# Where two stores of a four-layer graph network stand in the DMA queues

**Trace summary.** The page is one execution under the profiler, slowest core; times in us unless marked ns, Lnnn a source line. Parts: engine busy times, 40 slices in busy tenths (PEclk is TensorE's granted clock), DMA queues, the critical chain, the costliest instruction groups (busy, mean ns, idle before and its releaser), DMA issues. The chain is left out here.

```text
span 2752.2 us, 57824 instructions
## 1 busy us (share of the span) xinstructions
PE 2129.2 (77%) x13342; PEld 1722.1 (63%) x13342; DVE 2055.0 (75%) x5000; ACT 1742.0 (63%) x4659; POOL 1421.1 (52%) x1878
## 2 busy tenths in 40 slices
PE   1689999999678888846667663888888888898454
PEld 0689999999668888835666652555555555554333
DVE  6579999999747777658999993677777777776332
ACT  0355665666468888746666643788777777786332
POOL 0566667675465545037777755755444544410122
PEclk9999999999979999968988985999999999999555
DMA  0456666666558888737878873554444444442998
GB/s 15 109 155 178 191 186 184 192 178 183 178 159 255 264 265 265 236 116 213 248 241 240 244 228 121 151 147 140 138 139 139 140 139 138 139 130 88 386 409 333
DMA packets 495817, 522.88 MB, mean 190 GB/s; under 512 B 56056, under 2 KB 410880, under 8 KB 495680
## 3 DMA queue, kind: packets, MB, share of 16 engines
q1 hardware_dynamic: 457264, 430.58, 48.9%
q0 software_dynamic: 38416, 90.78, 12.6%
HBM read 339.91 MB, written 181.24 MB: 189 GB/s over the span
## 5 line engine op out<-in xcount | busy, mean ns | idle before, releaser
L864 POOL DMA_INDIRECT wide<-x_w,src_at x392 | 380.2, 970 | 173.2 <-issue 83.9
L796 PE MATMUL psum<-wide,sel 128*128 128x128 f32 x2352 | 428.8, 292 | 22.4 <-POOL sel L766 10.2
L796 PEld LDWEIGHTS psum<-wide,sel 128*128 128x128 f32 x2352 | 358.4, 208 | 28.0 <-issue 17.8
L795 PE MATMUL psum<-w_all,nhT 128*128 128x128 f32 x1568 | 313.4, 282 | 62.6 <-DMA wide<-rows_later 46.6
L795 PEld LDWEIGHTS psum<-w_all,nhT 128*128 128x128 f32 x1568 | 242.6, 195 | 74.5 <-issue 33.3
L1172 DVE TENSOR_TENSOR wide<-psum,wide 128x512 f32<-128x512 f32 x294 | 201.5, 685 | 67.4 <-PE psum L796 66.9
L766 POOL TENSOR_SCALAR sel<-ids,rel_now 128x128 f32<-128x128 f32 x392 | 232.3, 605 | 20.1 <-POOL rel_now L760 10.1
L1406 POOL DMA_INDIRECT wide<-x_w,src_at x196 | 196.6, 1003 | 84.6 <-issue 44.8
L864 POOL DMA_INDIRECT wide<-in_x,src_at x196 | 190.1, 970 | 86.8 <-issue 46.1
L1406 POOL DMA_INDIRECT wide<-x_w,dst_at x196 | 197.7, 1009 | 64.4 <-issue 62.9
L834 DVE BATCH_NORM_STATS2 o_st<-wide 128x6 f32<-128x256 f32 x588 | 205.7, 413 | 0.5 <-DVE wide L1172 0.3
(11 more groups left out here) (180 smaller groups left out, 5714.4 us busy)
## 6 DMA issues: line engine op xcount, KB each, us to landing
wide<-x_w SPq DMA_DIRECT2D x196, 520.0 KB, 11.8
x_w<-wide SPq DMA_DIRECT2D x147, 520.0 KB, 3.1
wide<-rows_later SPq DMA_DIRECT2D x1176, 64.0 KB
rows_later<-wide SPq DMA_DIRECT2D x147, 256.0 KB, 3.4
wide<-rows_first SPq DMA_DIRECT2D x392, 64.5 KB
wide<-in_x SPq DMA_DIRECT2D x49, 512.0 KB
newT<-wide SPq DMA_DIRECT2D x49, 512.0 KB, 3.2
wide<-newT SPq DMA_DIRECT2D x49, 512.0 KB, 11.6
```

Source lines behind the costliest of these rows:

```text
L795: pe.matmul(o, nhT[:, c, j * P:(j + 1) * P], node_w, start=True, stop=False)
L796: mm = pe.matmul(o, sel[:, c, j, :], win[:, i.phase, c * J + j, 0:D], start=node_w is None, stop=True)
L864: pool.indirect_dma_start(gx_[:, e.phase, k, :], None, x_in, bass.IndirectOffsetOnAxis(src_at[:, a, k:k + 1], 0)).then_inc(ga[a], 16)
```

**Timings so far.**

- median of 3 runs (lowest to highest): 2756.97 us (2755.84 to 2763.09)
- the profiled execution: its time, its span: 2753.69 us, 2752.2 us

**Task.**

```
h = relu(layernorm(x));  x = x + L0(h)   # 8 relations: a weight for each, mean over each relation's edges; root; bias
h = relu(layernorm(x));  x = x + L1(h)   # h @ self_weight + sums of h[src] @ (2 bases, coefficients by edge type)
h = relu(layernorm(x));  x = x + L2(h)   # tensor product with 9 edge attributes, summed by destination
h = relu(layernorm(x));  x = x + L3(h)   # the gated layer, below

# L3
att = sigmoid(h[src] @ W_att[:d] + h[dst] @ W_att[d:] + b_att)
messages = (h[src] @ W_msg + b_msg) * att
agg = segment_sum(messages, dst)
gi = agg @ W_ih.T + b_ih;  gh = h @ W_hh.T + b_hh
r, z = sigmoid(i_r + h_r), sigmoid(i_z + h_z);  n = tanh(i_n + r * h_n)
h_new = (1 - z) * n + z * h
out = gamma * (h_new - mean(h_new, 0)) * rsqrt(var(h_new, 0) + eps) + beta
```

**Change tried.** Two stores move.

In the gated layer, the store of the new states of step i is issued by SP in step i+1, after that step's loads of nodes and rows and its store of messages, instead of at the end of step i. In the second layer (kind 1), the store of results leaves the SP queue, where it stood between the loads of rows and the store of messages, and is issued from GpSimd's queue at the end of GpSimd's step. The first and third layers stay as they are.

```diff
@@ fused, pool_program
+                    def store(i):
+                        wait_apart(pool, s["o_sh"], i.value + 1)
+                        pool.dma_start(row_tile(x_out, i), res[:, i.phase]).then_inc(st[i.phase], 16)
+
                     def body(i):
...
                             selections(pool, sel_made, s["ndone"], i.plus(1), 1, copied, fresh)
+                        if kind == 1 and i.at_least(1):
+                            store(i.plus(-1))
                     steps(body)(pool)
+                    if kind == 1:
+                        store(number(LAST))
@@ fused, sp_program
                             load_rows(sp, s["ndone"], ms, wl, i.plus(AHEAD), row_w)
-                        if i.at_least(1):
+                        if kind != 1 and i.at_least(1):
                             store(i.plus(-1))
                         if has(i, LEAD):
                             store_messages(sp, s["msg"], ms, i.plus(LEAD), row_w)
                     steps(body)(sp)
-                    store(number(LAST))
+                    if kind != 1:
+                        store(number(LAST))
@@ gated_layer, sp_program
+                    def store_new(i):
+                        wait_apart(sp, s["new"], i.value * 2 + 2)
+                        sp.dma_start(newT[:, bass.ds(i.value * (NT * P), NT * P)],
+                                     newT_now[:, i.phase]).then_inc(st[i.phase], 16)
+
...
                             load_rows(sp, s["agg"], ms, wl, i.plus(AHEAD_G), D)
                         if has(i, LEAD_G):
                             store_messages(sp, s["msg"], ms, i.plus(LEAD_G), D)
-                        wait_apart(sp, s["new"], i.value * 2 + 2)
-                        sp.dma_start(newT[:, bass.ds(i.value * (NT * P), NT * P)],
-                                     newT_now[:, i.phase]).then_inc(st[i.phase], 16)
+                        if i.at_least(1):
+                            store_new(i.plus(-1))
                     steps(body)(sp)
+                    store_new(number(LAST))
```

**Forecast.** SP's queue was taken to hold both layers: late rows for TensorE in the gated layer, unbroken issuing in the second. 2757 - 53 (gated) - 20 (second) = 2684 us, with 8 chances in 10 for 2655 to 2722 us.

**Outcome.**

| | before | after |
|---|---|---|
| median (lowest to highest), us | 2757.72 (2755.84 to 2763.09) | 2668.27 (2664.19 to 2672.17) |
| span of the profiled execution, us | 2752.2 | 2666.1 |

The account below looks back on a forecast made before the run.

Parts of the forecast that it names:

- The gated layer's mechanism: Gated layer: row loads wait in SP's queue behind the new states' store; moving it ends TensorE's 1.77 us wait a step.
- The size: Gated layer: 1.1 us a step comes back over 48 steps, 53 us in all.
- the cap: Gated layer: gain limited to VectorE's 1.35 us wait a step for TensorE's product; then ScalarE and VectorE set the step.
- The second layer's mechanism: Second layer: SP issues without a pause, and the results' store holds 0.66 us of each 8.16 us step.
- the second layer's size: Second layer: 42 steps give 28 us at most; 20 us taken, with TensorE and ScalarE close behind and GpSimd issuing more.
- The feared way to the other side: Second layer loses about half a microsecond in 49 steps, gated layer gains nothing: about 2780 us; slower had chance 0.03.
- The rival's other half: Gated layer: ScalarE and VectorE's chain already holds the steps, not the rows, so nothing comes back; slower had chance 0.03.

**Why the prediction was right, and where one term was too small.**

**The gated layer's mechanism was right.** The prediction said that TensorE's wait for message rows, 1.77 us a step, came from the row loads standing in SP's queue behind a store that waits for the states of the step, and that it would end. It ended: 46 waits with 81.4 us in 800 us of the layer became a single wait of 5.3 us, and the layer went from 875.9 to 822.6 us. With this part alone the kernel took 2702.15 us. That the rows' place is what counts, and nothing else that the store held up, is shown by a kernel in which the store waited in its own step as before, with the node load and the message store behind it, and only the row loads went ahead of it: 2670.87 us, against 2668.27 for the whole change. The prediction called this wait nearly all of TensorE's other idle time; it was 81.4 of 98.75 us between 1700 and 2500 us, and 52.5 of 55.5 us in the middle of the layer, from 1800 to 2300 us. Before, the steps were also uneven, 16.2 to 18.6 us in the middle of the layer by the times of the stores; after, nearly all are 15.6 to 15.7 us.

**The size came out right as well, because the prediction asked what would bind next, and with some luck.** It gave back 1.1 us a step, 53 us, and not the whole 1.77, since VectorE's wait for TensorE's product was only 1.35 us a step and behind it ScalarE and VectorE would set the pace. Measured: 53.3 us. From first to last store of states a step fell by 1.14 us (16.52 to 15.38 us). In the middle of the layer, from 1800 to 2300 us, it fell by 1.32 us (17.00 to 15.68 us), which is nearly the whole of the 1.35 us, and VectorE's wait for that product fell by nearly as much there, 1.28 us (43.1 to 6.0 us, in 29 waits each); at the layer's ends less came back. So the cap held. The prediction gives no working for the cut from 1.35 to 1.1 us, so it is luck that the total agrees within 1 us. The rest of the 1.77 us did not come back because ScalarE had no more room. The busy times of the changed kernel and its waits, between 1800 and 2300 us:

```profile
1800.00:2300.00 500.00, 480.45 (x1918) 269.55 (x1917) 404.55 (x1055) 427.13 (x990) 277.40 (x320) 1.00 0.51 152
```

```profile
ACT nhT L1515 <- DVE masked L1638: 38.3, 32, 1.2
ACT masked L1544 <- DVE masked L1631: 31.3, 64, 0.5
```

In the first line the pairs are the busy times of TensorE's matmuls, its weight loads, VectorE, ScalarE and GpSimd with their counts; the waits are total, count and longest. At 15.67 us a step, ScalarE is busy for 427.13 / 500 x 15.67 = 13.39 us and waits (38.3 + 31.3) / 32 = 2.18 us for VectorE: 15.57 of 15.67 us. TensorE has the highest busy share, 480.45 of 500 us, and yet it does not set the step, as two kernels show. With one of its products left out in each half step its busy time fell to 433.47 of 500 us and the kernel gained 4 us; with 0.83 us a step taken off ScalarE the kernel gained 34 us and TensorE filled up to 496.78 of 500.

**The second layer's mechanism was right: SP's issuing sets its step.** The second layer gave back 33.0 of the 34.2 us that it and the third lost together. Between 860 and 1030 us SP waited for a semaphore once before, for 0.3 us, and not at all after: what it spends on its own commands fills the step. A store of four bytes added back to SP, with the large store still on GpSimd, put the step at 8.10 us again, exactly what it had been with the 520 KB store, and the kernel at 2704.28 us. This is what the Trainium skill says in "DMA: Bandwidth & Descriptors", section "Issuing engines are not separate DMA queues": DMAs started by different engines run on the same 16 DMA engines, so spreading the starts over engines saves only the sequencer's time for starting them. By that rule, the traces agree: what came back is the time that a start takes in SP's queue, 0.78 us a step, with 4 bytes as with 520 KB. The page adds that this time is usually small beside the DMA itself; here it was a tenth of a step (0.78 of 8.10 us).

**The step of the prediction that failed is the second layer's size: 20 us against 33.0.** It read the store's cost as the distance to the next command, 0.66 us, took 42 steps of it as a ceiling (28 us), and cut that to 20 because TensorE, ScalarE and GpSimd stood close behind. Both were wrong. The step fell by 0.78 us, not 0.66, because other gaps in SP's queue changed with it. Before, SP's timeline read:

```profile
906.99 0.62 SPq L915 DMA_DIRECT2D wide<-x_w  x1
909.50 3.98 SPq L746 DMA_DIRECT2D wide<-rows_later  x8
```

So 2.51 us went by between the start of the node load and that of the row loads. After, it was 1.57 us (897.00 to 898.57), while the eight row loads went from 3.98 to about 4.65 us. And nothing else took over: TensorE's wait for rows in this layer shrank from 18.2 us in 12 waits to 4.5 us in 5, between 860 and 1030 us, and no other wait of TensorE grew by over 2 us, though TensorE and ScalarE are now each busy 95% of the time there (161.87 and 161.84 of 170 us between 860 and 1030 us). TensorE's waits after:

```profile
PE psum L795 <- DMA wide<-rows_later: 4.5, 5, 1.4
PE psum L795 <- ACT nhT L1025: 2.6, 5, 0.9
```

SP's average cost of a command would have come nearer to the 0.78 us: 8.10 us over 11 commands is 0.74 us. With 0.74 us and no cut, 43 steps give 31.7 us.

**The feared way to the other side did not come.** The prediction named as its rival that the store on GpSimd delays the gathers. The store takes GpSimd 0.58 us, after a wait of 0.8 to 1.7 us for VectorE's results in the steps from 880 to 905 us. GpSimd had the time: before, it waited 44.3 us for ScalarE between 860 and 1030 us, and after, it does not wait for ScalarE there at all. By the program its gathers run three steps ahead of ScalarE's use of them. One such store:

```profile
899.93 0.58 POOL L880 DMA_DIRECT2D x_w<-wide  x1 [1.71 <-DVE wide L850]
```

ScalarE's waits for gathered rows in this layer were 8.3 us in five before (760 to 1060 us) and 10.6 us in five after (760 to 1030 us). The rival's other half, that the chain of ScalarE and VectorE already held the gated layer's steps, fell with the 53.3 us that came back there.

The total came out at 2668.27 us against a forecast of 2684, inside the range of 2655 to 2722 us; of the 16 us between them about 14 are the second layer's.

**What to carry to other kernels.**

In an in-order DMA queue, look for a command that waits on the end of a step and ask what stands behind it; if those are loads that another engine is waiting for, put the waiting store behind them, a step late. When a queue shows no waits and its commands repeat with the period of the step, its issuing may be the bound. Test it with a command of a few bytes, as here; if the step follows, moving any command to another engine's queue helps, however small its transfer. The step's time divided by its commands was the nearer price here (0.74 us, measured 0.78). Before you give back a whole wait, add up busy time and waits of the engine that looks second: here ScalarE, busy 85% of the time, set the step together with its waits for VectorE, and not TensorE with 96%.

**What the runs showed of the hardware.**

SP's pace in the second layer went with the number of its commands and not with their bytes or the gaps between single ones: 11 commands took 8.10 us with a store of 520 KB, 11 took 8.10 us with a store of 4 bytes (0.74 us each), and 10 took 7.32 us (0.73 us each). In the other kernels with this layer the same 43 steps gave 8.08 us with 11 commands and 7.25, 7.30 and 7.39 us with 10. The gaps moved about inside the step: with the four-byte store, the node load was followed by the row loads after 1.56 us as in the changed kernel, but the eight row loads took up to 4.87 us, where they had taken 3.98. The load on the DMA engines does not tell these two apart: they were busy 0.87 of the time in both, and 0.95 in the changed kernel. What sets this common pace, and why the gap ahead of the row loads shrank once the large store had left the queue, no run here tells; it stays open.
